# Pairing the fifth product of the up and q/k projections in the two halves of TensorE's rows

### What does this kernel compute?

```python
h = emb(x)                                     # 8000 x 192 table, id 0 gives zeros
z = layernorm(h);  h = h + attention0(z)       # qkv 192 -> 576, 12 heads, softmax, out 192 -> 192
x = layernorm(h)
x = x + attention1(ln1(x))
x = x + gelu(x @ mlp_w1 + mlp_b1) @ mlp_w2 + mlp_b2         # 192 -> 768 -> 192
xm = ln2(x);  comb = softmax of the top 2 of (xm @ gate_w.T + gate_b)
for e in range(4):
    moe += comb[..., e:e+1] * (gelu(xm @ exp_w1[e] + exp_b1[e]) @ exp_w2[e] + exp_b2[e])
out = h + x + moe
```

### What does the change do?

The weights of every second chunk of the up and q/k projections are laid out the other way about in `tail`: lo in partitions 0 to 63, hi in 64 to 127. The lo activation is written to both halves of `x[3]`, by a second VectorE subtraction in place of the zeros. The fifth product of a chunk then reads only 64 partitions, 0 to 63 in an even chunk and 64 to 127 in an odd one. The two are issued next to each other, between the four products of the even chunk and the four of the odd one. They write to different PSUM banks. The bank of the odd chunk is waited for before the pair. The string of steps is also changed. The v, out and gate projections keep their products as they were, and the last of them now multiplies the lo weights by the lo activation too, where it had zeros.

```diff
@@ -67,7 +67,7 @@
-ORDER = "AAFFFFAFFFFAFFFAFAAFAAFAFFFFAFFFAFFAFFAAFAFAAFAAFAFAFAFAFFAAAFFFAFAFFAFFAAAAAFAFAFAFAFAAFAAAFAAFAFAFAFAFAAFAF"
+ORDER = "AFAFFFAFFFFAFFFAFAAFAAFAFFFFAFFAFAFFAAFAAAAAFAFAAFAFFAAAFAFFFFAFFAFFAAAAAFAFAFFAFAFAAFFAFFAAFAAFAFAFAFAFAAFAF"
@@ -391,8 +391,6 @@
-            const(pool.memset(xa[3][EB:P, :].bitcast(F32), 0.0))
-            const(pool.memset(fa[3][EB:P, :].bitcast(F32), 0.0))
@@ -554,8 +552,16 @@
                     dve.wait_ge(split_hi, i + 1)
-                    dve.tensor_tensor(out=w.tail[EB:P, :], in0=s[EB:P, 0:w.cols], in1=w.tail[EB:P, :].bitcast(F32),
-                                      op=ALU.subtract).then_inc(split_done, 1)
+                    if w.cols % (2 * P):
+                        dve.tensor_tensor(out=w.tail[EB:P, :], in0=s[EB:P, 0:w.cols], in1=w.tail[EB:P, :].bitcast(F32),
+                                          op=ALU.subtract).then_inc(split_done, 1)
+                        continue
+                    raw_pairs = s[:, 0:w.cols].rearrange("p (c a n) -> p c a n", a=2, n=P)
+                    pairs = w.tail[:, :].rearrange("p (c a n) -> p c a n", a=2, n=P)
+                    dve.tensor_tensor(out=pairs[EB:P, :, 0, :], in0=raw_pairs[EB:P, :, 0, :],
+                                      in1=pairs[EB:P, :, 0, :].bitcast(F32), op=ALU.subtract)
+                    dve.tensor_tensor(out=pairs[0:EB, :, 1, :], in0=raw_pairs[0:EB, :, 1, :],
+                                      in1=pairs[0:EB, :, 1, :].bitcast(F32), op=ALU.subtract).then_inc(split_done, 1)
@@ -631,6 +637,8 @@
                     dve.tensor_tensor(out=xa[3][0:EB, :], in0=A[0:EB, 1, :], in1=xa[2][0:EB, :].bitcast(F32),
+                                      op=ALU.subtract)
+                    dve.tensor_tensor(out=xa[3][EB:P, :], in0=A[0:EB, 1, :], in1=xa[2][0:EB, :].bitcast(F32),
                                       op=ALU.subtract).then_inc(att_lo, 1)
@@ -701,6 +709,8 @@
                 dve.tensor_tensor(out=fa[3][0:EB, :], in0=U[1][0:EB, :], in1=fa[2][0:EB, :].bitcast(F32),
+                                  op=ALU.subtract)
+                dve.tensor_tensor(out=fa[3][EB:P, :], in0=U[1][0:EB, :], in1=fa[2][0:EB, :].bitcast(F32),
                                   op=ALU.subtract).then_inc(f_lo, 1)
@@ -809,14 +819,18 @@
-            def weights_first(dst, w, c0, m, x):
-
-                cols = slice(c0, c0 + m)
-                pe.matmul(dst, w.hi[:, cols], x[0][:, :], start=True, stop=False)
+            def four_products(dst, w, c, x, start, stop):
+
+                cols = slice(c * P, (c + 1) * P)
+                pe.matmul(dst, w.hi[:, cols], x[0][:, :], start=start, stop=False)
                 pe.matmul(dst, w.hi[:, cols], x[1][:, :], start=False, stop=False)
                 pe.matmul(dst, w.lo[:, cols], x[0][:, :], start=False, stop=False)
-                pe.matmul(dst, w.tail[:, cols], x[2][:, :], start=False, stop=False)
-                return pe.matmul(dst, w.tail[:, cols], x[3][:, :], start=False, stop=True)
+                return pe.matmul(dst, w.tail[:, cols], x[2][:, :], start=False, stop=stop)
+
+            def low_tail(dst, w, c, x, start, stop):
+
+                half = slice(EB * (c % 2), EB * (c % 2) + EB)
+                return pe.matmul(dst, w.tail[half, c * P:(c + 1) * P], x[3][half, :], start=start, stop=stop)
@@ -854,10 +868,14 @@
                         pe.wait_ge(qk_act, count(qk_act, g, C * L + 1))
-                    weights_first(A[:, (2, 0, 2)[i], :], wqk[L], 2 * i * P, P, xa).then_inc(qk_done, 1)
+                    one, two = A[:, (2, 0, 2)[i], :], A[:, (3, 1, 3)[i], :]
+                    four_products(one, wqk[L], 2 * i, xa, True, False)
                     if i == 2:
                         pe.wait_ge(qk_dve, count(qk_dve, g, C * L + 1))
-                    weights_first(A[:, (3, 1, 3)[i], :], wqk[L], (2 * i + 1) * P, P, xa).then_inc(qk_done, 1)
+                        apart(pe, g)
+                    low_tail(one, wqk[L], 2 * i, xa, False, True).then_inc(qk_done, 1)
+                    low_tail(two, wqk[L], 2 * i + 1, xa, True, False)
+                    four_products(two, wqk[L], 2 * i + 1, xa, False, True).then_inc(qk_done, 1)
@@ -943,10 +961,18 @@
                 if step == "up":
                     u = MH * b + i
-                    pe.wait_ge(f_lo, count(f_lo, g, 2 if b == 0 else 4))
-                    if any_yet(gelu_done, g, u - 1):
-                        pe.wait_ge(gelu_done, count(gelu_done, g, u - 1))
-                    weights_first(U[u % 2][:, :], w1[b], i * P, P, fa).then_inc(up_done, 1)
+                    if i % 2 == 0:
+                        pe.wait_ge(f_lo, count(f_lo, g, 2 if b == 0 else 4))
+                        if any_yet(gelu_done, g, u - 1):
+                            pe.wait_ge(gelu_done, count(gelu_done, g, u - 1))
+                        four_products(U[0][:, :], w1[b], i, fa, True, False)
+                        if any_yet(gelu_done, g, u):
+                            pe.wait_ge(gelu_done, count(gelu_done, g, u))
+                        apart(pe, g)
+                        low_tail(U[0][:, :], w1[b], i, fa, False, True).then_inc(up_done, 1)
+                        low_tail(U[1][:, :], w1[b], i + 1, fa, True, False)
+                    else:
+                        four_products(U[1][:, :], w1[b], i, fa, False, True).then_inc(up_done, 1)
```

### What does the profiler show before the change?

How to read it: one execution, slowest core, us unless ns; L and a number is a source line. 1 busy time by engine, 2 the same in 40 slices (tenths; PEclk the granted TensorE clock), 3 DMA queues, 4 the chain that set the end, 5 groups by cost and what they waited for, 6 DMA issues and landing times.

```text
span 4783.9 us, 100196 instructions
## 1 busy us (share of the span) xinstructions
PE 4503.7 (94%) x39744; PEld 3841.2 (80%) x39744; DVE 2182.4 (46%) x4908; ACT 1903.2 (40%) x2330; POOL 529.0 (11%) x536
## 2 busy tenths in 40 slices
PE   5799999999999999999999999999999999999998
PEld 4588888888888888888888888888888888878887
DVE  4444444444444444444444444444444444444441
ACT  0244343444443444443443443443443443433442
POOL 1101101101101011101011101011101011011000
PEclk8799999999999999999999999999999999999999
DMA  3000000000000000000000000000000000000000
GB/s 86 4 8 5 8 5 8 8 8 4 8 5 8 8 6 6 7 6 8 8 5 7 5 8 8 8 5 7 5 8 8 8 5 7 5 8 8 8 1 7
DMA packets 41083, 41.33 MB, mean 9 GB/s; under 512 B 12914, under 2 KB 36850, under 8 KB 40692
## 3 DMA queue, kind: packets, MB, share of 16 engines
q1 hardware_dynamic: 34548, 22.43, 1.7%
q0 software_dynamic: 6144, 12.59, 1.0%
HBM read 22.42 MB, written 12.58 MB: 7 GB/s over the span
## 4 chain that ended last, share of the span: by engine, by line
PE 77%; DVE 9%; issue 7%; ACT 3%; POOL 2%; DVEq 0%; SPq 0%; ACTq 0%; DMA 0%; POOLq 0%
PE db L969 18%; PE u L815 5%; PE att L880 5%; PE att L905 5%; PE ob L917 4%; PE u L818 4%; PE u L819 4%; PE u L817 4%; PE u L816 4%; DVE top L656 2%; PE att L815 2%; PE ob L923 2%; PE att L817 2%; PE att L818 2%; PE att L816 2%
## 5 line engine op out<-in xcount | busy, mean ns | idle before, releaser
L969 PE MATMUL db<-w,hid 128*128 128x192 f32 x7680 | 1370.7, 328 | 35.6 <-DVE xf L715 35.6
L512 ACT ACTIVATE hid<-u,b 128x512 f32<-128x512 f32 x960 | 657.6, 688 | 1607.7 <-PE u L819 1605.9
L969 PEld LDWEIGHTS db<-w,hid 128*128 128x128 f32 x7680 | 1235.1, 190 | 62.2 <-DVE xf L715 54.8
L656 DVE TENSOR_REDUCE top<-att 128x12 f32<-128x1536 f32 x256 | 450.3, 1759 | 306.9 <-PE att L880 306.9
L815 PE MATMUL u<-fa,w_hi 128*128 128x512 f32 x960 | 453.3, 472 | 60.0 <-issue 40.6
L484 ACT ACTIVATE prob<-att 128x1536 f32<-128x1536 f32 x256 | 371.7, 1452 | 236.7 <-PE att L905 235.7
L722 DVE SCALAR_TENSOR_TENSOR xf<-db,comb,xf 128x192 f32<-128x192 f32 x512 | 212.8, 416 | 546.8 <-PE db L969 546.8
L412 POOL TENSOR_SCALAR a_ve<-a_mv 128x4 f32<-128x4 f32 x96 | 22.0, 229 | 3413.7 <-DVE a_mv L589 3413.7
L819 PE MATMUL u<-fa,w_tail 128*128 128x512 f32 x960 | 391.4, 408 | 0.0
L818 PE MATMUL u<-fa,w_tail 128*128 128x512 f32 x960 | 391.3, 408 | 0.0
L817 PE MATMUL u<-fa,w_lo 128*128 128x512 f32 x960 | 391.1, 407 | 0.0
(11 more groups left out here) (181 smaller groups left out, 6983.9 us busy)
## 6 DMA issues: line engine op xcount, KB each, us to landing
out<-xf SPq DMA_DIRECT2D x128, 96.0 KB, 1.6
w<-in_exp_w SPq DMA_DIRECT2D x4, 576.0 KB, 10.2
emb<-in_table,idx POOLq DMA_INDIRECT x128, 2.6
hid<-in_exp_w SPq DMA_DIRECT2D x4, 384.0 KB, 4.7
hid<-in_exp_w SPq DMA_DIRECT2D x8, 192.0 KB, 4.2
hid<-in_qk_w SPq DMA_DIRECT2D x2, 384.0 KB, 4.6
hid<-in_qk_w SPq DMA_DIRECT2D x4, 192.0 KB, 5.0
w<-in_mlp_w SPq DMA_DIRECT2D x1, 576.0 KB, 7.6
```

What stands on the lines that cost most here:

```text
L512: act.activation(hid[:, b % 2, i, :], U[u % 2][:, :], ACT.Gelu, bias=b1[:, b, i:i + 1]).then_inc(gelu_done, 1)
L656: dve.tensor_reduce(top[:, i % 2, :, :].rearrange("p c (j r) -> p j c r", j=J)[:, :, :, D], A[:, :, 0:CW].rearrange("p j (c n) -> p j c n" ...
L969: mm = pe.matmul(dst, hid[:, b % 2, m, tok], w2[b][:, m, :], start=(b == 0 and m == 0), stop=(m == MH - 1))
```

### How fast was the old version?

| what | value |
|---|---|
| time, median of 3 runs | 4779.26 us (4778.47 to 4786.93) |
| profiled execution, its time and span | 4785.65 us, 4783.9 us |
| PE busy | 4503.7 us (94%), 39744 matmuls |
| PEld (weight loads, beside the matmuls) | 3841.2 us (80%) |
| DVE / ACT / POOL busy | 2182.4 (46%) / 1903.2 (40%) / 529.0 (11%) us |
| chain that ended last | PE 77%, DVE 9%, issue 7%, ACT 3%, POOL 2% |
| granted TensorE clock, mean | 0.976 of full |

### What happened to the run time?

Slower: a run takes 3.7% more time than it did.

The changed kernel took 4959.3 us (median of 4 runs, 4956.15 to 4963.75) against 4782.3 us before: 1.037 times as long, 95% interval 1.0352 to 1.0388. It is slower by 177 us.

What follows compares the result with a forecast made beforehand. The prediction took TensorE to bound the kernel. It added 70 us for the pairs' shape changes and 40 us for the extra VectorE pass to 4779 us, giving about 4890 us, range 4690 to 4965 us.

Steps and rivals of the forecast that it cites:

- TensorE bounds the kernel, and a full product costs 0.23 us whatever it multiplies: TensorE busy 4503.7 of 4783.9 us; 512-column matmuls follow every 0.23 us, whatever rows they use.
- overlapped as hoped: Up and q/k fifth products, 672 pairs: real overlap alone would give back about 0.2 us each, some 135 us.
- A pair is an excursion that costs about 0.4 us: Array-shape change in TensorE's dense stream: about 0.4 us in and out, so a pair costs 0.63 us, not 0.46.
- Taking 0.1 us a pair, 70 us, since halves might be cheaper to enter than quarters: Pairs in up and q/k: 0.1 us added each, about 70 us, likeliest, instead of 0.17 us each, 114 us.
- The extra VectorE pass, 40 us with one or two of six splits exposed: One 0.68 us pass added to each of 192 splits, some awaited by TensorE: adds 20 to 60 us, 40 taken.
- Reordered steps may win a few us back: The changed string of steps may win a few us back; no amount entered in the sum.
- The forecast of slower: Whole kernel slower by over 0.2%: chance 0.61.
- The way to a faster kernel, entering the halves for nothing: Up and q/k pairs cost 0.28 us without emptying the array: 121 us go, 40 return, about 4700 us; faster: chance 0.33.

### Why it was slower, and why the prediction of 4890 us came out low

The 177 us have two main causes: a second VectorE pass lengthened splits that TensorE waits for, and a half-height product in a dense stream of full-height ones costs a change of the array's shape on either side. Putting the fifth products back to full height, in the same place and order, took the ratio from 1.037 to 1.0203 (80 us). Taking away the second pass as well took it to 1.0051 (73 us). The fifth products' new place keeps some 19 us and the new string of steps 6, within its uncertainty.

These steps have the granted clock in them. Between groups of four sequences that ran wholly at the upper level of the clock, the second pass cost 3.0 us (146.8 against 143.8), 95 us in 32 groups, and the halves 1.4 us (148.2 against 146.8), 44 us. The mean granted clock was 0.980 with neither, 0.985 with the second pass and 0.979 with both. By the missing share of the span (one less the granted clock, times the span) that gave an estimated 23 us back for the pass and took 31 us more for the halves. Why the clock moved so is open.

- **TensorE bounds the kernel, and a full product costs 0.23 us whatever it multiplies.** Right: with all fifth products at full height, four products in a row took 0.93 us in q/k, with zeros in half of each fifth product and without. The two halves also overlapped as hoped: 0.51 us of busy time for a pair of 506 ns each.
- **A pair is an excursion that costs about 0.4 us.** Right where full products of the same projection follow, and it was read from the score blocks of 32 rows in the trace before. A pair costs 0.64 us by the timeline (1.10 us from the full product before it to the second behind it, less 0.46), and 0.63 had been worked out. With the halves kept apart, so that each goes in and out alone, a lone half took 0.62 us and the kernel 5392.15 us. With four halves in a row the excursion took 0.87 us, one price of 0.41 for four products. So the price is for the change of shape, not for the streaming: two halves at once do not disturb each other. The weights behind a change of shape were loaded with the start of their matmul and not 0.2 us ahead. By the Trainium skill, TensorEngine Tiling (Array Packing), section Key Properties, changing the tiling mode drains the engine; these gaps agree. By the Trainium skill, TensorE: Matmul & The Clock Gate, section Measured speedup vs the span model, a pack of tiles lasts one matmul's duration plus about 4 ns for each further tile; the lone half at 0.49 us and the pair at 0.50 agree.
- **Taking 0.1 us a pair, 70 us, since halves might be cheaper to enter than quarters.** The discount had no row behind it, and halves are not cheaper. The total came near (80 us) by luck, for two other reasons. Ten of the 21 pairs of each group are not followed by full products of their own projection, and cost little or nothing: before a block of scores the same stretch took 1.64 us with the pair and 1.65 with full rows. The other eleven come to about 50 us, by the six in q/k at 1.10 against 0.93 us and the five in up at 1.111 against 1.015 on average. And the granted clock, which the sum left out, was lower with the halves (0.979 against 0.985), an estimated 31 us.
- **The extra VectorE pass, 40 us with one or two of six splits exposed.** This term was mis-sized: it measured 73 us. TensorE waited 34 us more for the up splits and 26 more for the out splits. Another 25 us came from a wait that was not looked at: the addition that frees the down product's bank stands behind the split in VectorE's queue, and the idle time before the next down product rose from 0.66 to 1.48 us once in each group. The three make 85 us; the time moved by 73, with an estimated 23 us coming back through the granted clock. VectorE was busy 46% of the time before and after; its share said nothing of this.
- **Reordered steps may win a few us back.** Half right. In the changed kernel the new string is worth 20 us (4980.95 us with the old one): with the old one TensorE waited 31.7 us for the second bank, with the new one 1.6. In the old kernel it is worth nothing measurable (ratio 1.0012): at the upper clock a group took 143.5 us in place of 142.7, about 25 us in all, and the mean granted clock was 0.981 in place of 0.976, which gives an estimated 24 us back.
- **Missing from the sum:** the second bank is now waited for one product earlier. With full rows the fifth product started 0.35 us behind the fourth, in step with the GELU that frees the bank. It is worth about 19 us, by subtraction of two kernels whose intervals stand just apart, and 12 us between groups at the upper clock, whose ranges overlap. The granted clock is missing too.

The forecast of slower held, and the range to 4965 us held the time; the value was 70 us low, by the VectorE pass (33 us more than taken), the missing term (19) and the halves (10). The 10 hide two errors that offset each other: the shape cost 44 us at one clock where 70 were taken, and the clock was left out. The way to a faster kernel, entering the halves for nothing, is refuted by the timelines.

### What carries over to other kernels?

Half-height products came out even here when two pairs stood together (0.87 us against 0.92 for four full products) or right before products that are in another shape already: price the excursion first (0.4 us here), then the overlap (0.23 us for a pair). Before adding work to an engine with room to spare, list what stands behind that work in its queue and which of it frees a buffer for the bounding engine. Where a product needs a second bank earlier, look at when that bank was last freed. Where two runs differ in granted clock, compare stretches at one level of it before a difference is put down to the change.

### What was not expected of the hardware?

- A lone 64-row product and a pair in the two halves cost nearly the same, 0.62 and 0.64 us, and a second pair right behind adds 0.23 us.
- A pair of 64-row products directly before a block of 32-row products cost nothing more than full products there (1.64 and 1.65 us), though the shape still changes from halves to quarters between them.
- A third pass in a VectorE split delayed its end by 0.80 us, more than the 0.68 us that it lasts. Before, the last pass started 0.61 us after the first, so passes overlapped a little at their ends; with three they start 0.70 and 0.71 us apart.
- A kernel in which TensorE waited longer was granted the higher clock: 0.985 with the second pass and 0.980 without, 0.981 with the new string in the kernel before and 0.976 with the old. But the halves, with the same waits (385.6 and 383.9 us), had 0.979 against 0.985, and the changed kernel with the old string waited longest (410.8 us) and had 0.977. No run here tells what decides it.
